# A middle layer's steps reordered, a residual moved into the experts before it, and eight transposes without a reader in each turn

**Profile.** The page is one execution under the profiler, slowest core; times in us unless marked ns, Lnnn a source line. Parts: engine busy times, 40 slices in busy tenths (PEclk is TensorE's granted clock), DMA queues, the critical chain, the costliest instruction groups (busy, mean ns, idle before and its releaser), DMA issues.

```text
span 1644.9 us, 23467 instructions
## 1 busy us (share of the span) xinstructions
PE 1301.9 (79%) x6856; PEld 913.8 (56%) x6856; DVE 930.9 (57%) x2664; ACT 526.1 (32%) x998; POOL 733.7 (45%) x926
## 2 busy tenths in 40 slices
PE   1268787877888839999999367777777499999997
PEld 0245554555555526666666255555556357766675
DVE  6555865766666544444444367877776334444443
ACT  1024344434554412222222244444443111111111
POOL 6553263444121234444454345555555334444553
PEclk9878899789999679999999777777777689999999
DMA  6456447445766251211211532221100181110000
GB/s 156 83 107 88 66 93 143 79 66 115 149 132 132 67 170 56 65 64 63 65 64 42 160 121 83 88 87 54 62 11 13 42 303 32 30 31 29 28 25 11
DMA packets 97448, 134.69 MB, mean 82 GB/s; under 512 B 18208, under 2 KB 80302, under 8 KB 96304
## 3 DMA queue, kind: packets, MB, share of 16 engines
q1 hardware_dynamic: 77536, 93.52, 24.2%
q0 software_dynamic: 16416, 38.46, 7.6%
q10 hardware_dynamic: 3376, 1.22, 0.4%
HBM read 75.43 MB, written 35.73 MB: 68 GB/s over the span
## 4 chain that ended last, share of the span: by engine, by line
PE 57%; DVE 16%; POOL 9%; issue 6%; ACT 5%; DMA 4%; SPq 1%; another core or an unknown queue 1%; ACTq 0%; DVEq 0%; POOLq 0%
PE ebank L1942 8%; PE ebank L1953 8%; PE ebank L1164 8%; PE ebank L1176 7%; PE mbank L1506 4%; PE bank L597 3%; DVE top_a_a L967 2%; PE ebank L1963 2%; PE ebank L1186 2%; PE bank L679 2%; PE av_bank L653 2%; POOL fine_a L454 1%; PE s_bank L620 1%; DVE product_a L852 1%; DMA prob_a<-in_L_attn_Wo 1%
## 5 line engine op out<-in xcount | busy, mean ns | idle before, releaser
L967 DVE TENSOR_REDUCE top_a_a<-s_bank 128x4 f32<-128x1024 f32 x128 | 156.5, 1223 | 122.6 <-PE s_bank L620 113.2
L796 ACT ACTIVATE prob_a<-s_bank 128x1024 f32<-128x1024 f32 x128 | 130.4, 1019 | 80.7 <-PE s_bank L641 76.9
L1942 PE MATMUL ebank<-w,exT 128*128 x312 | 143.0, 602 | 0.7 <-ACT exT L1988 0.7
L1506 PE MATMUL mbank<-w2T_m,fhT_m 128*128 128x256 f32 x512 | 143.0, 443 | 0.0
L1953 PE MATMUL ebank<-w,ehT 128*128 x624 | 141.2, 379 | 0.9 <-ACT ehT L1996 0.9
L1164 PE MATMUL ebank<-w,exT 128*128 x284 | 135.4, 600 | 0.6 <-ACT exT L1211 0.6
L1176 PE MATMUL ebank<-w,ehT 128*128 x568 | 134.4, 380 | 0.8 <-ACT ehT L1217 0.8
L1506 PEld LDWEIGHTS mbank<-w2T_m,fhT_m 128*128 128x128 f32 x512 | 119.0, 232 | 23.1
L1123 POOL DMA_INDIRECT ex<-rows_d,tile_row x71 | 72.8, 1025 | 119.6 <-DVE sent_to L1249 103.6
L1953 PEld LDWEIGHTS ebank<-w,ehT 128*128 128x128 f32 x624 | 115.6, 190 | 15.7 <-issue 1.6
L531 POOL DMA_INDIRECT rows_d<-h_a,row_i_a x64 | 63.7, 995 | 128.8 <-DVE row_i_a L1053 113.8
(11 more groups left out here) (348 smaller groups left out, 2664.2 us busy)
## 6 DMA issues: line engine op xcount, KB each, us to landing
w<-in_L_ffn_W SPq DMA_DIRECT2D x16, 1024.0 KB, 8.8
qs_a<-parts_q_a SPq DMA_DIRECT2D x96, 128.0 KB
ks_a<-parts_k_a SPq DMA_DIRECT2D x96, 128.0 KB, 6.4
w<-in_L_ffn_w SPq DMA_DIRECT2D x16, 512.0 KB, 5.0
image_a<-in_x SPq DMA_DIRECT2D x4, 1024.0 KB, 7.0
h_d<-rec_a SPq DMA_DIRECT2D x4, 1024.0 KB, 3.8
x_a<-h_d SPq DMA_DIRECT2D x16, 256.0 KB, 3.8
h_d<-h_a SPq DMA_DIRECT2D x16, 256.0 KB, 2.7
```

Source lines behind the costliest of these rows:

```text
L796: nc.scalar.activation(prob[:, j % 4].rearrange("p g t s -> p (g t s)"), s2_bank[:].rearrange("p g s -> p (g s)"), ACT.Exp, scale=HD ** -0 ...
L967: nc.vector.tensor_reduce(top[:, j].rearrange("p g t -> p (g t)"), s1_bank[:].rearrange("p g (t s) -> p (g t) s", t=TPI), axis=AX, op=ALU. ...
L1506: last = nc.tensor.matmul(b[:, t * D:(t + 1) * D], hT[:, f, t * P:(t + 1) * P], w2T[:, f, :], start=False, stop=f == FC - 1)
L1942: last = nc.tensor.matmul(bank[1 + n % 2][:], xT[j % 2][:, ch, :], w[:, bass.ds(e, 1), at:at + 512].rearrange("p a f -> p (a f)"), start=c ...
```

**Timings so far.**

- Time, median of 3 runs: 1646.1 us (1643.71 to 1647.52)
- Profiled execution: its own time, its span: 1646.75 us, 1644.9 us
- Busy share of the span: TensorE, VectorE, ScalarE, GpSimd: 79%, 57%, 32%, 45%
- Longest chain, share by engine: TensorE, VectorE, GpSimd, ScalarE, DMA: 57%, 16%, 9%, 5%, 4%
- Mean granted clock of TensorE: 0.874
- Costliest groups of the middle: the second product (L1506), its weight loads: 143.0 us, 119.0 us

**Task.**

```python
h = _layernorm(h + _L0_attn_ref(h, ...))          # h1 of the kernel
h = _layernorm(h + _L0_ffn_ref(h, ...))           # two of eight experts per token; h2 of the kernel
h = _layernorm(h + _L1_attn_ref(h, ...))          # the middle; h3 of the kernel
h = _layernorm(h + _L1_ffn_ref(h, ...))           # one of eight experts per token

def _L1_attn_ref(x, ...):
    def quantum_circuit(v):
        return jnp.cumprod(jnp.cos(v), axis=-1)   # over 16 features
    xh = x.reshape(B, T, H, dk)
    attn_out = quantum_circuit(xh).reshape(B, T, C)
    x1 = layer_norm(x + attn_out, gamma1, beta1)
    q = quantum_circuit(x1[..., :nq])             # the first 16 features
    h = jnp.einsum('btq,fq->btf', q, w1) + b1     # 16 -> 1024
    ffn_out = jnp.einsum('btf,cf->btc', jax.nn.relu(h), w2) + b2
    return layer_norm(x1 + ffn_out, gamma2, beta2)
```

**Patch.** Attention no longer stores h1. It writes a pair (1, 0) behind each scattered row; the first experts compare the tile's expert with the token's two choices as before, get a third sum from the pair, which is 1 where the tile is the token's first expert and 0 where it is the second, multiply the row's h1 with it into `y`, and add the weighted result to that. The middle loads only `ya` and `yb`; A0 is gone, and A1 adds those two. STEPS gets a new order. ScalarE's step `h2` is cut into `h2` and `tn`, and F1 into `qT` (the transposes of the small stack and their copy) and F1. A new step `fill` on TensorE, between T and `qT`, makes eight 128 by 128 transposes of the identity into a PSUM bank that nothing reads.

```diff
-                 ("p2_6", "t"), ("av_2", "t"), ("p1_6", "n"), ("tprd_4", "n2"), ("lg", "p"), ("store", "p"),
+                 ("p2_6", "t"), ("av_2", "t"), ("p1_6", "n"), ("tprd_4", "n2"), ("lg", "p"),
...
-            def store(i):
-                sp.wait_ge(q["h1_ok"], i + 1)
-                sp.dma_start(h1_v[i], h1[i % 2][:, :, 0:D]).then_inc(h1_out[i % 2], 16)
-
             turns({"ld": load, "tokin": tokin, "weights": weights, "stq": lambda i: stack(i, "q", qs, (0, 1, 0)), "stk": lambda i: stack(i, "k", ks, (0, 0, 1)),
-                   "sw": shift_rows, "store": store})
-            for u in range(2):
-                sp.wait_ge(h1_out[u], 16 * IMAGES // 2)
+                   "sw": shift_rows})
             sp.sem_inc(s["quiet0"], 1)
...
-                c.run(nc.gpsimd.memset(h1[u][:, :, D:ROW0], 0.0))
+                c.run(nc.gpsimd.memset(h1[u][:, :, D + 6:D + 7], 1.0))
+                c.run(nc.gpsimd.memset(h1[u][:, :, D + 7:D + 8], 0.0))
...
-                    dve.wait_ge(h1_out[i % 2], 16 * (i // 2))
...
-    chosen = sb("chosen", [P, 2, 2])
-    own = [sb(f"own{u}", [P, 2]) for u in range(YR)]
+    chosen = sb("chosen", [P, 3, 2])
+    own = [sb(f"own{u}", [P, 3]) for u in range(YR)]
+    result = sb("result", [P, D])
...
-                    out=chosen[:], in0=tail[:, D:D + 2].unsqueeze(1).to_broadcast([P, 2, 2]), scalar=tile_sum[:, j:j + 1],
-                    in1=tail[:, D + 2:D + 6].rearrange("p (a k) -> p a k", k=2), op0=ALU.is_equal, op1=ALU.mult))
+                    out=chosen[:], in0=tail[:, D:D + 2].unsqueeze(1).to_broadcast([P, 3, 2]), scalar=tile_sum[:, j:j + 1],
+                    in1=tail[:, D + 2:D + 8].rearrange("p (a k) -> p a k", k=2), op0=ALU.is_equal, op1=ALU.mult))
                 c.link(nc.vector.tensor_reduce(own[u][:], chosen[:], axis=AX, op=ALU.add))
-                nc.vector.tensor_tensor(sent_to[u][:], own[u][:, 1:2], outside[:, j:j + 1], ALU.max).then_inc(own_ok, 1)
+                c.run(nc.vector.tensor_tensor(sent_to[u][:], own[u][:, 1:2], outside[:, j:j + 1], ALU.max))
+                nc.vector.tensor_scalar(y[u][:], tail[:, 0:D], own[u][:, 2:3], None, ALU.mult).then_inc(own_ok, 1)
...
-                nc.vector.tensor_tensor(y[u][:], bank[4 + j % 2][:, 0:D], b[:, bass.ds(e, 1), width:width + D].rearrange("p a f -> p (a f)"),
+                if j >= 1:
+                    dve.wait_ge(y_ok, j)
+                nc.vector.tensor_tensor(result[:], bank[4 + j % 2][:, 0:D], b[:, bass.ds(e, 1), width:width + D].rearrange("p a f -> p (a f)"),
                                         ALU.add).then_inc(biased, 1)
                 dve.wait_ge(biased, j + 1)
-                nc.vector.tensor_scalar(y[u][:], y[u][:], own[u][:, 0:1], None, ALU.mult).then_inc(y_ok, 1)
+                dve.wait_ge(own_ok, j + 1)
+                nc.vector.scalar_tensor_tensor(out=y[u][:], in0=result[:], scalar=own[u][:, 0:1], in1=y[u][:], op0=ALU.mult, op1=ALU.add).then_inc(y_ok, 1)
...
-        STEPS = [("load", "n2"), ("A1", "n"), ("root0", "n"), ("h2", "n"), ("SC", "m"), ("root1", "m"), ("RTa", "n"), ("x1", "m"),
-                 ("T", "p"), ("XQ", "m"), ("qsin", "m"), ("D", "p"), ("rk", "p"), ("RTb", "n"), ("sin", "n"), ("prep", "n"),
-                 ("SQa", "m"), ("qc", "m"), ("x1g", "m"), ("R2", "f"), ("root2", "f"), ("SQb", "m"), ("F1", "m"), ("R", "p"), ("scatter", "p"),
-                 ("B2", "f"), ("A0", "n1"), ("root3", "f"), ("h2b", "n"), ("F2", "m"), ("h3", "f")]
-        AHEAD = {"n2": 2, "n1": 1, "n": 0, "m": -1, "f": -2, "p": -3}
+        STEPS = [("load", "n2"), ("A1", "n"), ("root0", "n"), ("SC", "m"), ("h2", "n"), ("root1", "m"), ("x1", "m"), ("h2b", "n"), ("tn", "n"),
+                 ("XQ", "m"), ("qsin", "m"), ("T", "p"), ("RTa", "n"), ("RTb", "n"), ("prep", "n"), ("SQa", "m"), ("R2", "f"), ("x1g", "m"),
+                 ("qc", "m"), ("SQb", "m"), ("sin", "n"), ("root2", "f"), ("D", "p"), ("fill", "m"), ("qT", "m"), ("rk", "p"), ("B2", "f"), ("root3", "f"),
+                 ("R", "p"), ("F1", "m"), ("h3", "f"), ("scatter", "p"), ("F2", "m")]
+        AHEAD = {"n2": 2, "n": 0, "m": -1, "f": -2, "p": -3}
 
...
-            def load_h(i):
+            def load(i):
                 if i >= RING:
                     sp.wait_ge(q["sum_ok"], i - RING + 1)
-                sp.dma_start(hin[i % RING][:], h1_v[i]).then_inc(h_in[i % RING], 16)
-
-            def load_y(i):
-                sp.dma_start(ya[i % RING][:], y_v[0, i]).then_inc(h_in[i % RING], 16)
+                sp.dma_start(ya[i % RING][:], y_v[0, i]).then_inc(y_in[i % RING], 16)
                 sp.dma_start(yb[i % RING][:], y_v[1, i]).then_inc(y_in[i % RING], 16)
 
             def constants():
...
             constants()
-            for i in range(RING):
-                load_h(i)
             sp.wait_ge(s["quiet1"], 4)
-            load_y(0)
-            load_y(1)
+            load(0)
+            load(1)
             more_constants()
-            load_y(2)
-            turns({"load": load, "prep": prefetch})
+            load(2)
...
-            def A0(i):
-                u = i % RING
-                pool.wait_ge(h_in[u], 32 * (i // RING + 1))
-                nc.gpsimd.tensor_tensor(hin[u][:], hin[u][:], ya[u][:], ALU.add).then_inc(q["part_ok"], 1)
...
-            def F1(i):
+            def qT_(i):
...
                 for t in range(TPI):
                     last = nc.tensor.transpose(bank[0][0:QS, t * P:(t + 1) * P], qstack[:, t, :].bitcast(F32), ident[:])
                 last.then_inc(q["qT_ps"], 1)
+
+            def fill(i):
+                if i == 0:
+                    pe.wait_ge(q["tr_ok"], 6)
+                for k in range(8):
+                    nc.tensor.transpose(bank[3][:, 128 * (k % 4):128 * (k % 4) + 128], ident[:], ident[:])
+
+            def F1(i):
                 pe.wait_ge(q["qT_ok"], i + 1)
                 for b in range(4):
...
                 normal(i, 0, sum_, h2[i % 2], q["h2_ok"])
+
+            def tn(i):
                 act.wait_ge(q["h2_ok"], i + 1)
...
                 nc.scalar.activation(qT[:], bank[0][0:QS, 0:SEQ], ACT.Copy).then_inc(q["qT_ok"], 1)
+
+            def F1(i):
                 for b in range(4):
...
             def A1(i):
                 u = i % RING
-                dve.wait_ge(q["part_ok"], i + 1)
-                dve.wait_ge(y_in[u], 16 * (i // RING + 1))
+                dve.wait_ge(y_in[u], 32 * (i // RING + 1))
                 if i >= 1:
                     dve.wait_ge(q["h2_ok"], i)
-                nc.vector.tensor_tensor(flat(sum_), flat(hin[u]), flat(yb[u]), ALU.add).then_inc(q["sum_ok"], 1)
+                nc.vector.tensor_tensor(flat(sum_), flat(ya[u]), flat(yb[u]), ALU.add).then_inc(q["sum_ok"], 1)
                 dve.wait_ge(q["sum_ok"], i + 1)
```

More of the change, by code:

```diff
@@ L118, in tower @@
     with ctx:
-        h0_d, h1_d = (dram(n, (TOKENS, D)) for n in ("h0_d", "h1_d"))
+        h0_d = dram("h0_d", (TOKENS, D))
         rows0_d = dram("rows0_d", (E * SLOTS, ROW0), I32)
@@ L165, in tower @@
         with nc.Block() as block:
-            used = attention(nc, block, a, s, zones("_a"), ctx0, load_weights, h0_d, h1_d, rows0_d, ident, before, ones, iota8, cnt,
+            used = attention(nc, block, a, s, zones("_a"), ctx0, load_weights, h0_d, rows0_d, ident, before, ones, iota8, cnt,
                              lane, tile_no, ones8, sends0, minus_half)
@@ L169, in tower @@
             ctx0.close()
-            middle(nc, block, a, s, ctx, zones("_m"), load_weights, lambda sp, e: load_bias(sp, 1, bias1, e, s["w_in1"][e]), h1_d, y0_d, rows1_d, ident, before, ones, iota8, cnt, away1, rank1, minus_half)
+            middle(nc, block, a, s, ctx, zones("_m"), load_weights, lambda sp, e: load_bias(sp, 1, bias1, e, s["w_in1"][e]), y0_d, rows1_d, ident, before, ones, iota8, cnt, away1, rank1, minus_half)
             last_experts(nc, block, s, ctx, zone1, weights1, bias1, load_weights, load_bias, rows1_d, gate1_d, out, cnt, rank1, away1,
@@ L211, in tile_maps, with attention @@
     return build, tile_sum, tile_expert, row_i, outside
-def attention(nc, block, a, s, zone, sems, load_weights, h0_d, h1_d, rows0_d, ident, before, ones, iota8, cnt, lane, tile_no, ones8, sends0,
+def attention(nc, block, a, s, zone, sems, load_weights, h0_d, rows0_d, ident, before, ones, iota8, cnt, lane, tile_no, ones8, sends0,
               minus_half):
@@ L229, in attention @@
     h0_v = h0_d.rearrange("(i t p) d -> i p t d", t=TPI, p=P)
-    h1_v = h1_d.rearrange("(i t p) d -> i p t d", t=TPI, p=P)
     with ExitStack() as psum:
@@ L298, in attention @@
         q = {n: sem("a_" + n) for n in names}
-        x_in, h1_out, shift_in = (sem.pair("a_" + n) for n in ("x_in", "h1_out", "shift_in"))
+        x_in, shift_in = (sem.pair("a_" + n) for n in ("x_in", "shift_in"))
         rows_out = [s["rows_out0"], s["rows_out0_odd"]]
@@ L1273, in _, with middle @@
                     g2(j - 1)
-            dve.wait_ge(own_ok, count)
+            dve.wait_ge(c.sem, c.n)
```

(32 more changed lines are left out.)

**Predicted.** In the middle neither VectorE nor TensorE was taken as full; VectorE's waits were to shrink. Sixteen images at 1.3 us (0.9 order, 0.4 addition) give 21 us, the middle's start about 2, attention 0 to 3: 1622 us, range 1600 to 1645.

**Effect.** Run time went down by 2.5%.

The kernel after takes 1602.99 us (median of four runs, 1600.27 to 1608.8), the kernel before 1645.63 us beside it: a ratio of 0.9746, 95% interval 0.9713 to 0.9778, or 42.6 us less. The forecast was 1622 us.

The account below looks back on a forecast made before the run.

Parts of the forecast that it names:

- The order saves about 0.9 us of waits an image: Middle stage: VectorE's waits of near 3.7 us an image fall to near 2.8 us in the new order.
- the wait before XQ: Middle, new order: VectorE's remaining wait from the end of SC over GpSimd's root to x1, near 2.8 us with gaps.
- The addition taken from GpSimd is worth 0.4 us an image, since VectorE stretches while GpSimd works: Middle: GpSimd loses an addition of 1.28 us, credited with 0.4 us an image through shorter VectorE operations.
- The filling transposes count nothing: Middle, TensorE: fillers would shorten the second product's first half (5.77 us), but TensorE has slack behind VectorE; nothing counted.
- The forecast's way to the slower side: Middle: long sines precede the stack's copy, fillers the stack; TensorE's loop sets 22.3 us a turn, kernel 1656 us; slower 0.13.
- The first experts hide the new product: First experts: TensorE busy 285.9 of 287 us and VectorE 132, so the new product there is hidden.
- Attention loses its stores, 0 to 3 us: Attention: the stores it no longer makes are worth 0 to 3 us.
- The start of the middle is 2 us shorter: Start of the middle: one addition and three loads fewer, about 2 us.

**Why the prediction was right, and too small.**

The direction, the place (the middle's steady turns) and the range were right; the saving came out at 42.6 us where 24 were forecast. The main cause of the outcome: two additions on GpSimd, A0 (h1 added to `ya`) and h2b (a constant row added to h2), each held up an operation of VectorE that ran beside it in every turn. With A0 the small product `minus` took 1.31 us where it takes 0.17, and with h2b the scan took 2.30 us where it takes 1.23. The change removes A0 and, by the new order, puts h2b where VectorE waits anyway. VectorE's busy time in a turn fell from 16.78 to 14.51 us and its idle time from 4.77 to 4.25: 2.27 of the 2.78 us by which the turn got shorter are busy time, although no operation of VectorE was taken out of the turn. The order was needed for a second reason too: the old one had a closed loop through TensorE that kept about half of that gain from showing.

- **"The order saves about 0.9 us of waits an image."** Right as to the waits: with the new order and the fillers, but A0 and the stores of h1 left in, VectorE's idle time fell from 4.77 to 3.83 us a turn, and the wait before XQ, forecast at 2.8 us with its gaps, measured 2.6. What the order does to VectorE's own work was put at nothing, and this is the term that was missed: in that same kernel its busy time fell from 16.78 to 15.39 us a turn, and the scan, no longer beside h2b, from 2.30 to 1.23. That kernel took 1611.32 us. In the kernel before, with h2b moved alone, the scan came down likewise, the turn went from 21.54 to 20.51 us and the kernel to 1629.32 us (0.9914).
- **"The addition taken from GpSimd is worth 0.4 us an image, since VectorE stretches while GpSimd works."** The direction of the mechanism was right; as a size 0.4 us holds only in the new order. With the old order kept, taking A0 away brought the turn from 21.54 to 20.50 us and the kernel to 1628.48 us (0.9900). Put back into the new order, it lengthened VectorE's work by 0.88 us a turn, but 0.42 us of this went into waits that VectorE had anyway, and the turn grew by 0.46 us. The forecast did not work out such a difference, so that the smaller value lies near its 0.4 us is luck. The price could be read before: `minus` stood with 0.55 us on average, and the scan took 1.2 us in the first three turns and 2.30 in the later ones.
- **Why the two do not simply add.** With the old order and both additions out of the way the turn was 20.48 us, as with each alone. There the second product, the routing transposes, the logits, the choice of the experts on VectorE (D), the range reduction behind D, the sines, and the copy of the small stack behind them close a loop of 20.5 us through TensorE. The prediction saw only VectorE's own sequence as the limit of the old order. With D also moved behind the small circuit the turn was 19.60 us and the kernel took 1610.99 us; the whole new order brought the turn to 18.31 us without fillers, 18.76 with them.
- **"The filling transposes count nothing."** They count against the change: without them the kernel took 1594.24 us (0.9694) where the whole change took 1602.99 (0.9746), 0.45 us a turn in the traces. TensorE has slack on average, but the fillers stand in program order ahead of the transposes of a stack that was ready, and VectorE's wait for the logits went with them, from 3.7 to 0.2 us in eight turns. The forecast's way to the slower side, a loop through TensorE at 22.3 us a turn with the fillers ahead of the stack, named this place; that figure was given without a sum, and the loss was real, only small. The first half of the second product, 5.77 us, which the forecast read as at the lower clock, stood at a granted clock of 0.60, mostly but not wholly at the lower level.
- **"The first experts hide the new product."** Right: VectorE's work there rose from 131.8 to 161.4 us in a stage that TensorE fills.
- **"Attention loses its stores, 0 to 3 us."** Not shown. The experts' first product starts at 611.8 to 618.5 us in three traces with the stores and at 612.5 to 619.2 us in five without.
- **"The start of the middle is 2 us shorter."** The stretch from the first experts' first product to the first image's second product fell by 2.2 us (342.34 to 340.18) where only the data path was changed and the old order kept; with the new order it is 343.98 us, so the new order fills its pipeline 3.8 us later and takes this back.

How two engines hold each other up is told by the Trainium skill, "SBUF — State Buffer", section "SBUF: two separate sides": VectorE and GpSimd share a pair of ports, which whoever starts first holds for the whole instruction, against VectorE's operations with two SBUF inputs or in a two-port mode. The traces agree: `minus` started with A0 at 1125.76 and ended at 1127.07, 0.04 us after A0; the scan, with two SBUF inputs, started 0.07 us behind h2b and took 1.07 us longer than without it; the bn_stats on SBUF, with one input, kept 418 to 419 ns before and after, beside GpSimd's roots too. That `minus`, which has one SBUF tensor as input, ran in a two-port mode no trace here shows. By that section's rule the forecast would have charged each such meeting with what is left of the other engine's instruction, up to the 1.28 us of a GpSimd addition; the runs show 1.14 us for `minus` and 1.07 us for the scan, and 1.04 and 1.03 us of the turn when A0 or h2b was taken out of the way alone.

What stays open: the timed intervals with and without fillers against the kernel before still touch, though the single times do not; what brings the turn from 19.60 to 18.31 us was not taken apart; and what in the new order makes the pipeline's start longer was not tried. For the 1.29 us the traces show one candidate: in the kernel with 19.60 us the scan and the addition behind it hold up GpSimd's root, 1.07 and 1.20 us on the chain of waits, where the new order without fillers shows 0.22 to 0.24 and 0.71 to 0.72 us.

**What to carry to other kernels.**

Before you order two engines' steps by their waits, look for operations that take longer than the same operation elsewhere, above all small ones: a 0.17 us product at 1.31 us tells of a neighbour, and the price is the neighbour's length, not its own. Put an elementwise operation of GpSimd where VectorE waits for a third engine, and look in the other direction too: a long operation of VectorE can stand beside a small one of GpSimd that is on the chain. When a fix gives less than its busy time, look at the chain for the next loop: here two fixes of 1.04 and 1.03 us a turn gave 1.06 together until one step was moved out of the loop behind them. And what a removed operation is worth depends on the order around it: the same addition was worth 1.04 us a turn in the old order and 0.46 in the new one.

**What the runs showed of the hardware.**

- An operation of VectorE with one or two numbers per partition pays for a meeting like a large one: `minus` 0.17 us free and 1.31 us beside an addition of 1.27 us, a cast 0.17 and 1.19 us.
- It goes both ways: GpSimd's operation on two numbers took 0.22 us alone and 1.13 us beside the scan.
- Issuing indirect DMAs on GpSimd (1.12 and 1.28 us) beside the scan did not lengthen the scan, which stayed at 1.23 us. The `minus` that ran beside the first issue took 0.45 us where others take 0.17, and the second issue took 1.28 us there and 0.96 us in the old order without A0 and with h2b and D moved; neither cause was tested.
- Eight transposes a turn moved TensorE's granted clock in the middle from 0.78 to 0.80, and the first half of the second product from 5.34 to 5.06 us on average.
